# Expert rows of a mixture of experts scattered to (token, choice) places during the expert rounds, and the sums fed by plain loads

## The chip, the core and the metric

The kernel is one program on one core of a Trainium2 chip. Its engines are TensorE (PE in the profile, its weight loads PEld), VectorE (DVE), ScalarE (ACT), GpSimd (POOL) and SyncE (SP, which here only issues DMAs). The metric is the device time of one execution in microseconds; the median of three runs stands for the kernel.

## What is computed

The reference is one block with four parts on x of 4 x 256 tokens and 256 channels: a selective state-space scan over a context, a mixture of eight experts (two choices for each token), a cross attention with 32 heads of 8 channels, and a feed-forward part in block-shared 8-bit steps. The change lies in the second part and at the passage to the third:

```python
routing_weights = softmax_integer(xf @ w_gate.T)
top_w, top_i = jax.lax.top_k(routing_weights, 2)
top_w = top_w / top_w.sum(axis=-1, keepdims=True)
...
for e in range(E):
    h = jax.nn.silu(xf @ w1[e].T) * (xf @ w3[e].T)
    out = out + combine[:, e:e + 1] * (h @ w2[e].T)
...
k, v = jnp.split(ctx @ Wkv, 2, axis=-1)
q = apply_axial_rope(q, pos_map)
k = apply_axial_rope(k, ctx_pos_map)
```

For the inputs of the reference the eight experts get 468, 283, 213, 239, 206, 219, 232 and 188 rows. In tiles of 128 rows, each of one expert, that is 19 tiles (4, 3 and then 2 for each); the kernel always runs 23, so tiles 19 to 22 hold no row, and the last tile of each expert has empty slots behind its rows.

## The kernel before

A token's normalized row is stored to DRAM (`normed_rows`, two float16 halves in 1 KB, stored by `store_normed`). VectorE works out for each (token, choice) a slot among the 23 x 128 slots, and a product on TensorE (`token_mm`) turns that into the token of each slot (`token_of`, L1663); an empty slot gets 0. The signal `tokens_known` then starts the gathers.

**The rounds.** `expert_round` (L842) lets TensorE work on several tiles at once: transposes of the hidden rows of tile r-2, of the input rows of tile r, up products of tile r-1, down products of tile r-2. Engines run their instructions in the written order; a wait holds everything behind it on that engine. GpSimd gathers the rows of each tile with an indirect DMA (`gather_rows`, L511; twelve buffers, from tile 12 on three in turn), splits weights into halves between the first gathers (`split_piece`), and then turns K by its position, token tile by token tile, four linked instructions and one gather a turn (L537 to L549). VectorE multiplies the gated halves (`gate_h`, L1693), copies the down product of each tile into one of two buffers (`copy_down`, L1700, which waits for the store of the tile two before), and between these quantizes the two weights of the last part in four steps each (`quant_weights`, L1564 to L1602, at tiles 12 to 15 and 17 to 20). SP stores each tile's 128 KB to `expert_out` (`store_rows`, L450) and, on the way, loads the two weights that are quantized (`fw_raw`).

**The passage.** When all 23 stores have landed, GpSimd gathers for each of eight token tiles the row of each of its two choices (L557), into four pairs of buffers:

```python
for t in range(NT):
    need(pool, combined, t - 3)
    for s in range(2):
        pool.indirect_dma_start(
            gat[t % 4][s], None, expert_out,
            bass.IndirectOffsetOnAxis(ap=slots_i[:, s, t:t + 1].bitcast(U32), axis=0),
            ).then_inc(gathered[t % 4], 16)
```

VectorE adds both, weighted, to the residual (L1724, L1726), makes the low half of K for this token tile (`low_halves`, L1718, from ScalarE's float16 copy), and takes the statistics (L1405). After tile 3 it makes the moments of the first half and, after tile 4, normalizes that half (L1423); then the second half. ScalarE meanwhile clears the stack of V, casts K and V, takes the square roots (`deviation`, L1120), copies the two transposed weights (L1285, L1287) and the transposed activations (L1201). TensorE transposes each normalized half (L735) and projects the queries (`project_q`, L876), 8 matmuls after the first half and 24 after the second. Then the attention begins. SP loads the parameters of the late parts (`late_s`, L456, 1.5 MB) once the last down product is done.

## Time and profile before

| | before |
|---|---|
| median of 3 runs (lowest, highest) | 609.53 us (609.24, 609.65) |
| the profiled execution, its own time | 611.55 us |
| its span, first to last instruction | 609.7 us |
| PE busy, share of the span | 476.1 us, 78% |
| DVE busy | 405.3 us, 66% |
| ACT busy | 341.3 us, 56% |
| POOL busy | 280.1 us, 46% |
| mean granted TensorE clock, share of full speed | 0.901 |

The profile is taken in one execution. Busy shares are means over stages with different limits; what a stage is worth is read from the waits in that stage. A chain of waits leads from the last instruction back through whatever released it, and the engines' timelines show each instruction with the idle time before it and what ended that.

### The profile page before, as it was taken

The page shows a single profiled execution, that of the slowest core. Times are in us where ns is not written, and L with a number is a line of the kernel's source. Part 1 is how long each engine was busy: PE and PEld are TensorE (multiplying, and loading weights), DVE is VectorE, ACT ScalarE, POOL GpSimd, SP SyncE. Part 2 cuts the span into 40 slices and gives each one's busy share as a digit, 9 for nine tenths or more (in the row PEclk, how much of TensorE's full clock was granted, in tenths as well). Part 3 has the DMA queues.
Part 4 walks back from the last instruction along what each step waited for, and adds up shares of the span by engine and source line. Part 5 has one row for each costly group of instructions (what it writes and reads, how often), then busy time and mean ns, then how long its engine had stood idle before and what let it go on. Part 6 is the DMA issues. An engine that isn't in the chain of part 4 may idle for free.

```text
span 609.7 us, 9623 instructions
## 1 busy us (share of the span) xinstructions
PE 476.1 (78%) x3176; PEld 277.5 (46%) x3176; DVE 405.3 (66%) x588; ACT 341.3 (56%) x496; POOL 280.1 (46%) x274
## 2 busy tenths in 40 slices
PE   4363987788786899999999996178888888986565
PEld 1111323232254477777777775163333333742234
DVE  2869999999988212111533333756888884599995
ACT  1495788788857222223323226736999997116362
POOL 0001788888800899998654002758611112600042
PEclk9755999999996899999999999577999999997586
DMA  8900000000068611003122104300000000000001
GB/s 313 397 2 1 0 2 0 0 0 2 0 243 318 257 47 44 27 18 104 47 45 104 25 18 147 99 12 2 2 2 1 0 0 3 1 1 0 1 26 44
DMA packets 12229, 35.87 MB, mean 59 GB/s; under 512 B 1720, under 2 KB 8000, under 8 KB 10656
## 3 DMA queue, kind: packets, MB, share of 16 engines
q1 hardware_dynamic: 10320, 30.25, 13.3%
q0 software_dynamic: 1872, 5.11, 3.0%
q8 instruction: 25, 0.41, 0.3%
q14 instruction: 12, 0.10, 0.1%
HBM read 30.24 MB, written 5.11 MB: 58 GB/s over the span
## 4 chain that ended last, share of the span: by engine, by line
PE 46%; DVE 14%; ACT 6%; issue 4%; DMA 2%; POOL 2%; ACTq 0%; DVEq 0%; POOLq 0%
PE ps L815 14%; PE ps L837 10%; PE ps L925 4%; ACT work L1320 4%; PE ps L915 3%; PE ps L825 2%; POOL weights L557 1%; DVE weights L1764 1%; PE ps L910 1%; DMA weights<-expert_rows,slots 1%; DVE stats L1405 1%; PE ps L1102 1%; PE ps L1008 1%; DVE weights L1567 1%; PE ps L876 1%
## 5 line engine op out<-in xcount | busy, mean ns | idle before, releaser
L482 POOL TENSOR_TENSOR weights<-weights,work 128x1024 f32<-128x1024 f32 x31 | 73.2, 2360 | 74.8 <-DVE weights L1502 73.6
L815 PE MATMUL ps<-weights,work 128*128 x552 | 91.1, 320 | 0.6 <-ACT work L1237 0.5
L1764 DVE TENSOR_REDUCE weights<-ps 128x1024 f32 (+1 forms) x64 | 78.1, 1226 | 16.0 <-PE ps L910 15.9
L1693 DVE TENSOR_TENSOR work<-work,ps 128x704 f32<-128x704 f32 x23 | 20.4, 888 | 93.9 <-PE ps L815 89.3
L698 PE MATMUL ps<-weights,constants 128*128 128x512 f32 x128 | 62.7, 613 | 17.3 <-POOL weights L482 17.3
L1502 DVE TENSOR_TENSOR_SCAN weights<-weights,ps 128x1024 f32<-128x1024 f32 x32 | 73.2, 2286 | 2.8 <-ACT weights L1162 0.2
L1320 ACT ACTIVATE work<-ps 128x512 f32<-128x512 f32 x128 | 70.1, 601 | 8.3 <-PE ps L915 7.8
L815 PEld LDWEIGHTS ps<-weights,work 128*128 128x128 f16 x552 | 52.6, 97 | 32.3 <-issue 1.3
L837 PE MATMUL ps<-weights,work 128*128 x276 | 63.4, 379 | 0.7 <-ACT work L1250 0.7
L1248 ACT ACTIVATE work<-ps 128x384 f32<-128x384 f32 x23 | 11.3, 490 | 90.8 <-PE ps L825 90.8
L837 PEld LDWEIGHTS ps<-weights,work 128*128 128x128 f32 x276 | 51.5, 189 | 8.3 <-issue 1.0
L915 PE MATMUL ps<-work 32*128 32x256 f16 x256 | 35.9, 279 | 13.7 <-ACT work L1320 12.3
L600 POOL COPY work<-weights 128x256 f32 (+1 forms) x32 | 12.7, 400 | 71.0 <-PE ps L925 70.5
L698 PEld LDWEIGHTS ps<-weights,constants 128*128 128x128 f32 x128 | 22.2, 190 | 47.8 <-POOL weights L482 30.2
L1170 ACT ACTIVATE work<-ps 128x1024 f32<-128x1024 f32 x31 | 31.6, 1018 | 18.8 <-POOL weights L482 12.1
L1162 ACT ACTIVATE weights<-weights 128x1024 f32<-128x1024 f32 x32 | 36.3, 1136 | 5.5 <-DVE weights L1491 5.5
L1496 DVE TENSOR_TENSOR ps<-weights,ps 128x1024 f32<-128x1024 f32 x32 | 38.7, 1209 | 1.1 <-PE ps L676 1.0
L557 POOL DMA_INDIRECT weights<-expert_rows,slots x16 | 15.6, 977 | 46.6 <-DMA expert_rows<-work 42.0
L635 POOL TENSOR_TENSOR weights<-weights 128x256 bf16<-128x256 bf16 x6 | 7.2, 1197 | 62.9 <-ACT weights L1382 62.9
L925 PE MATMUL ps<-work 128*32 128x256 f32 x512 | 35.1, 393 | 0.0
L501 POOL TENSOR_TENSOR weights<-weights,mix_params 128x704 f16<-128x704 f32 x20 | 30.5, 1527 | 1.6
L1242 ACT ACTIVATE work<-ps 128x704 f32<-128x704 f32 x23 | 17.4, 757 | 24.7 <-PE ps L815 24.7
(266 smaller groups left out, 967.1 us busy)
## 6 DMA issues: line engine op xcount, KB each, us to landing
weights<-in_w SPq DMA_DIRECT2D x8, 1408.0 KB, 14.7
weights<-in_w SPq DMA_DIRECT2D x8, 768.0 KB, 9.4
expert_rows<-work SPq DMA_DIRECT2D x23, 128.0 KB, 1.7
work<-in_ffn_w SPq DMA_DIRECT2D x2, 1024.0 KB, 5.0
weights<-in_late SPq DMA_DIRECT2D x1, 1536.0 KB, 7.2
resid<-in_x SPq DMA_DIRECT2D x1, 1024.0 KB, 8.7
weights<-in_bc_select SPq DMA_DIRECT2D x1, 1024.0 KB, 10.8
normed_rows<-work SPq DMA_DIRECT2D x2, 512.0 KB, 8.0
```

The source lines that it names most:

```text
L482: nc.gpsimd.tensor_tensor(state[k % 4], state[k % 4], crow[k % 2], ALU.mult).then_inc(prod_done, 1)
L698: last = mm(ps[:, 6 + h, :], ident, state[k % 4][:, h * 512:(h + 1) * 512], start=False, stop=(n == NST - 1))
L815: last = mm(ps[:, 2 * m + h, 0:IC], xgt[b][:, (2 * px + k) * P:(2 * px + k + 1) * P], w13h[:, bass.ds(e, 1), m, k, h * IC:(h + 1) * IC, pw ...
L837: last = mm(ps[:, 7, 0:H], ht[b][:, j, :], w2s[:, bass.ds(e, 1), j, :].rearrange("p a n -> p (a n)"), start=(j == 0), stop=(j == KI - 1))
L915: return mm(ps[:, 4 + j % 2, t * L:(t + 1) * L], qkt[b][r, (2 + t) * P:(3 + t) * P], qkt[(b + 3) % TURN][r, 4 * P:6 * P], start=(t == 0), ...
L925: last = mm(ps[j * HS:(j + 1) * HS, 7, 0:L], vu[b % 2][:, t, j * HS:(j + 1) * HS], pexp[b % 2][:, (j * 2 + t) * L:(j * 2 + t + 1) * L], st ...
L1162: A(decay[k % 4], dts[:, d, :], ACT.Exp, scale=acoef[:, n + d * NST:n + d * NST + 1]) \
L1170: A(crow[k % 2], ps[:, 4:6, :], ACT.Copy).then_inc(c_copied, 1)
L1320: A(pexp[b % 2][:, 2 * j * L:2 * (j + 1) * L], ps[:, 4 + j % 2, :], ACT.Exp, scale=float(1.0 / np.sqrt(HD))).then_inc(exp_done, 1)
L1496: v.tensor_tensor(u_b, dtu[:, k // NST, :], u_b, ALU.mult).then_inc(drive_done, 1)
L1502: v.tensor_tensor_scan(state[k % 4], decay[k % 4], driven(k).rearrange("p a n -> p (a n)"), 0.0, ALU.mult, ALU.add).then_inc(scan_done, 1)
L1764: v.tensor_reduce(rows[:, 2 * half:2 * half + 2, :, 24], ps[:, 2 * half:2 * half + 2, :].rearrange("p j (t k) -> p j t k", t=2), AX.X, ALU ...
```

## The change

Each expert row is written to the place of its (token, choice) in a tensor of 1 + 2048 rows, so that the passage reads plain blocks. Row 0 takes the rows of empty slots. Token numbers are now 1 to 1024 for the first choice and 1025 to 2048 for the second: that is the destination of a slot (`dest_of`), and less 1024 its token (`token_of`, which costs one more linked instruction); `normed_rows` gets an extra row 0 for empty slots.

GpSimd is busy with weights until tile 9, so SP still stores tiles 0 to 8, to a tensor of their own (`early_rows`), and reloads each later (`reload_rows`) into two buffers that lie in the space of the second quantized weight; GpSimd scatters them (`scatter_old`). Tiles 9 to 22 it scatters from VectorE's buffers (`scatter_fresh`). Each scatter first waits until the one before it has landed. VectorE's copy of tile i waits for the scatter of tile i-2, and its last step on the second weight for all nine old ones. In the passage SP loads both choices of a token tile with one DMA (256 KB), and GpSimd makes the low halves of K, after the clearing of the stack of Q, which it starts without the sixteen gathers ahead of it. A few unused semaphores go.

```diff
@@ SP
-                    sp.dma_start(expert_out[i * P:(i + 1) * P, :], yrow[b]).then_inc(row_out[b], 16)
-                for i in range(SLOT_TILES):
+                    sp.dma_start(early_rows[i * P:(i + 1) * P, :], yrow[b]).then_inc(row_out[b], 16)
+                def reload_rows(j):
+                    sp.wait_ge(row_out[j % 2], 16 * (j // 2 + 1))
+                    need(sp, old_out[j % 2], 16 * (j // 2))
+                    sp.dma_start(old[:, j % 2, :], early_rows[j * P:(j + 1) * P, :]).then_inc(old_in[j % 2], 16)
+                for i in range(EARLY_TILES):
                     store_rows(i, i % 2)
...
                 sp.wait_ge(down_mm, SLOT_TILES)
                 sp.dma_start(late_s, late).then_inc(in_late, 16)
+                for b in range(2):
+                    sp.wait_ge(row_sent[b], 16 * sent_by(SLOT_TILES, b))
+                for j in range(2):
+                    sp.wait_ge(old_out[j], 16 * ((EARLY_TILES + 1 - j) // 2))
+                for t in range(NT):
+                    need(sp, combined, t - 3)
+                    sp.dma_start(gat[t % 4], expert_out[1:, :].rearrange("(s t p) h -> p t s h", s=2, p=P)[:, t]) \
+                        .then_inc(gathered[t % 4], 16)
@@ GpSimd
+            def scatter_rows(i, rows, done):
+                for sent in last_sent[-1:]:
+                    pool.wait_ge(sent, 16 * sum(1 for other in last_sent if other is sent))
+                last_sent.append(done)
+                pool.indirect_dma_start(
+                    expert_out, bass.IndirectOffsetOnAxis(ap=dest_of[:, i:i + 1].bitcast(U32), axis=0), rows, None) \
+                    .then_inc(done, 16)
...
+                gather_rows(HELD + TURNED + t)
+                scatter_fresh(EARLY_TILES + t)
                 rope_link(nc.gpsimd.tensor_tensor(a, k, cs, ALU.mult))
...
                 pool.wait_ge(k_roped, t + 1)
-                gather_rows(HELD + TURNED + t)
+                scatter_old(t)
+            scatter_fresh(EARLY_TILES + NT)
+            for j in range(NT, EARLY_TILES):
+                scatter_old(j)
+            for i in range(EARLY_TILES + NT + 1, SLOT_TILES):
+                scatter_fresh(i)
...
+            for t in range(NT):
+                dst = of_units(kst, t)
+                pool.wait_ge(cast_hi, 2 * t + 2)
+                nc.gpsimd.tensor_tensor(dst[:, :, :, 16:24], xn[:, t, :].rearrange("p (g j r) -> p g j r", g=8, r=HD),
+                                        dst[:, :, :, 0:8], ALU.subtract).then_inc(stacked, 1)
@@ VectorE
+                if m == 1 and step == 3:
+                    for j in range(2):
+                        dve.wait_ge(old_out[j], 16 * ((EARLY_TILES + 1 - j) // 2))
...
-            v.tensor_copy(token_of[:], ps[:, 7, 0:SLOT_TILES]).then_inc(tokens_known, 1)
+            link(v.tensor_scalar(far, ps[:, 7, 0:SLOT_TILES], T + 0.5, float(T), ALU.is_gt, ALU.mult))
+            v.tensor_tensor(token_of[:], ps[:, 7, 0:SLOT_TILES], far, ALU.subtract).then_inc(tokens_known, 1)
+            v.tensor_copy(dest_of[:], ps[:, 7, 0:SLOT_TILES])
...
-                need(dve, row_out[b], (i // 2) * 16 if isinstance(i, int) else (i - b) * 8)
+                if i - 2 < EARLY_TILES:
+                    need(dve, row_out[b], (i // 2) * 16)
+                else:
+                    dve.wait_ge(row_sent[b], 16 * sent_by(i - 1, b))
...
-                    low_halves(kst, xn[:, t, :], t, 2 * t + 2, 16)
```

How the instructions stand now, at three places. First GpSimd's loop in the rounds, one turn of it before (the gather of tile 15 and the turn that ends with that of tile 16; `work`, `rope_scratch` and `zeros` are the three buffers for gathered rows, `row_mm` counts the tiles that TensorE has transposed):

```order
L511 DMA work<-normed_rows,token_of_slot 128x512 [waits row_mm,k_roped]
L543 TENSOR_TENSOR mix_params<-normed,angles 128x256
L544 TENSOR_TENSOR constants<-normed,signed_sin 128x128 [waits rope_step]
L545 TENSOR_TENSOR constants<-normed,signed_sin 128x128 [waits rope_step]
L546 TENSOR_TENSOR normed<-mix_params,constants 128x256 [waits rope_step]
L511 DMA rope_scratch<-normed_rows,token_of_slot 128x512 [waits row_mm,k_roped]
```

and the same turn now:

```order
L542 DMA rope_scratch<-normed_rows,token_of_slot 128x512 [waits row_mm]
L571 DMA expert_rows<-work,dest_of_slot 2049x256 [waits old_out0,down_copied]
L594 TENSOR_TENSOR mix_params<-normed,angles 128x256
L595 TENSOR_TENSOR constants<-normed,signed_sin 128x128 [waits rope_step]
L596 TENSOR_TENSOR constants<-normed,signed_sin 128x128 [waits rope_step]
L597 TENSOR_TENSOR normed<-mix_params,constants 128x256 [waits rope_step]
L571 DMA expert_rows<-w_quant_t,dest_of_slot 2049x256 [waits row_sent0,old_in1,k_roped]
```

The gather stands ahead of the rotary work, and two scatters have come in: that of a fresh tile from `work`, that of an older one from the space of the weight (`w_quant_t`).

Second, GpSimd at the end of the rounds. Before, all of the gathers of the passage stood here (sixteen; the rows between repeat):

```order
L511 DMA rope_scratch<-normed_rows,token_of_slot 128x512 [waits row_mm,k_roped]
L557 DMA weights<-expert_rows,slots 128x256 [waits down_mm,row_out1,row_out0]
L557 DMA weights<-expert_rows,slots 128x256 x7
L557 DMA weights<-expert_rows,slots 128x256 [waits combined]
L557 DMA weights<-expert_rows,slots 128x256
L564 MEMSET weights 128x4096
```

and now, from the last older tile on:

```order
L571 DMA expert_rows<-w_quant_t,dest_of_slot 2049x256 [waits row_sent1,old_in0]
L571 DMA expert_rows<-work,dest_of_slot 2049x256 [waits old_out0,down_copied]
L571 DMA expert_rows<-work,dest_of_slot 2049x256 [waits row_sent0,down_copied]
L571 DMA expert_rows<-work,dest_of_slot 2049x256 [waits row_sent1,down_copied]
L611 MEMSET weights 128x4096 [waits down_mm]
L617 TENSOR_TENSOR weights<-normed,weights 128x8x4x8 [waits cast_hi,stack_ones]
L617 TENSOR_TENSOR weights<-normed,weights 128x8x4x8 [waits cast_hi] x7
L620 MEMSET weights 128x256 [waits vst_zero]
```

Five scatters of fresh tiles end the rounds, and the low halves stand between the two clearings. Third, SP from the last tiles on, before:

```order
L448 DMA work<-in_ffn_w 128x2048 [waits wquant]
L450 DMA expert_rows<-work 128x256 [waits down_copied] x9
L456 DMA weights<-in_late 128x3072 [waits down_mm]
L467 DMA out_x<-resid 128x256 [waits f2_done] x6
L467 DMA out_x<-resid 128x256 [waits f2_last] x2
```

and now:

```order
L474 DMA work<-in_ffn_w 128x2048 [waits wquant]
L463 DMA w_quant_t<-early_rows 128x256 [waits old_out0,row_out0]
L463 DMA w_quant_t<-early_rows 128x256 [waits old_out1,row_out1]
L479 DMA weights<-in_late 128x3072 [waits down_mm]
L486 DMA weights<-expert_rows 128x2x256 [waits old_out0,old_out1,row_sent1,row_sent0]
L486 DMA weights<-expert_rows 128x2x256 x3
L486 DMA weights<-expert_rows 128x2x256 [waits combined] x4
```

The late load has no store ahead of it, and the eight loads of the passage wait behind it for the last scatters.

## Rows read from the trace of the kernel before

**Rows 1.** VectorE in the rounds, timeline: start us, us, line, operation [idle before, releaser]

```profile
350.71 0.89 DVE L1693 TENSOR_TENSOR work<-work,ps 128x704 f32<-128x704 f32 x1 [4.12 <-PE ps L815]
351.52 2.28 DVE L1600 SCALAR_TENSOR_TENSOR w_quant_t<-work,dt_proj 128x2048 bf16<-128x2048 f32 x1
353.72 0.42 DVE L1700 TENSOR_SCALAR work<-ps 128x256 f32<-128x256 f32 x1
357.91 0.89 DVE L1693 TENSOR_TENSOR work<-work,ps 128x704 f32<-128x704 f32 x1 [3.77 <-PE ps L815]
360.50 0.42 DVE L1700 TENSOR_SCALAR work<-ps 128x256 f32<-128x256 f32 x1 [1.70 <-PE ps L837]
```

**Rows 2.** Chain of waits after the rounds: start us, us, engine or DMA

```profile
372.16 3.88 DMA expert_rows<-work
...
395.56 2.75 DMA weights<-expert_rows,slots
```

**Rows 3.** TensorE's timeline in the passage

```profile
396.69 3.45 PE L876 MATMUL ps<-weights 128*128 128x256 f32 x8 [0.78 <-ACT weights L1201]
402.42 1.35 PE L735 MATMUL ps<-constants,normed 128*128 128x128 f32 x8 [2.28 <-DVE normed L1423]
403.57 6.81 PE L876 MATMUL ps<-weights 128*128 128x256 f32 x24
```

**Rows 4.** VectorE's timeline ahead of the first gather

```profile
195.35 0.18 DVE L1663 CAST token_of_slot<-ps 128x23 int32<-128x23 f32 x1 [0.39 <-PE ps L774]
```

**Rows 5.** GpSimd's timeline: a gather beside VectorE, the loop, a low half of Q

```profile
197.88 1.96 POOL L511 DMA_INDIRECT rope_scratch<-normed_rows,token_of_slot  x1 [0.30 <-issue]
...
284.94 0.95 POOL L511 DMA_INDIRECT zeros<-normed_rows,token_of_slot  x1 [0.30 <-issue]
...
288.91 0.98 POOL L511 DMA_INDIRECT work<-normed_rows,token_of_slot  x1 [0.27 <-POOL normed L546]
...
292.92 0.98 POOL L511 DMA_INDIRECT rope_scratch<-normed_rows,token_of_slot  x1 [0.27 <-POOL normed L546]
...
411.23 0.67 POOL L590 TENSOR_TENSOR weights<-weights 128x256 f16<-128x256 f32 x1
```

**Rows 6.** DMA issues, last number us to landing; gathers issued at 318.93, 333.32, 197.88

```profile
weights<-expert_rows,slots POOLq DMA_INDIRECT x16, 2.8
...
zeros<-normed_rows,token_of_slot POOLq DMA_INDIRECT x1, 4.9
...
rope_scratch<-normed_rows,token_of_slot POOLq DMA_INDIRECT x1, 4.0
...
rope_scratch<-normed_rows,token_of_slot POOLq DMA_INDIRECT x1, 6.6
...
expert_rows<-work SPq DMA_DIRECT2D x23, 128.0 KB, 1.7
...
weights<-in_late SPq DMA_DIRECT2D x1, 1536.0 KB, 7.2
```

**Rows 7.** VectorE's timeline in the passage, token tile 0

```profile
380.45 0.49 DVE L1724 SCALAR_TENSOR_TENSOR resid<-weights,gate_weights,resid 128x256 f32<-128x256 f32 x1 [2.79 <-DMA weights<-expert_rows,slots]
380.98 0.48 DVE L1726 SCALAR_TENSOR_TENSOR resid<-weights,gate_weights,resid 128x256 f32<-128x256 f32 x1
381.38 0.42 DVE L1718 TENSOR_TENSOR weights<-normed,weights 128x256 f16<-128x256 f32 x1
381.71 0.42 DVE L1405 BATCH_NORM_STATS2 stats<-resid 128x6 f32<-128x256 f32 x1
```

**Rows 8.** ScalarE's timeline in the passage

```profile
385.81 1.28 ACT L1120 ACT_TABLE_LOAD   x1
...
390.24 1.92 ACT L1285 ACTIVATE w_quant_t<-ps 128x1024 bf16<-128x1024 bf16 x2
```

**Rows 9.** Windows of 1 us: window, us, PE busy, granted clock, DMA share, GB/s

```profile
403.00:404.00 1.00, 1.00 (x7) 0.56 0.00 0
...
406.00:407.00 1.00, 1.00 (x5) 0.74 0.00 0
```

More of the change, by code:

```diff
@@ L37 @@
 HELD = 12
+EARLY_TILES = 9
 TURNED = 3
@@ L124, in held_until, with sent_by @@
     return i - HELD + 1 if i < HELD + TURNED else i - TURNED + 1
+def sent_by(i, b):
+    return sum(1 for n in range(EARLY_TILES, i) if n % 2 == b)
 def unrolled(count, stages):
@@ L260, in build @@
         gathered = [sem(f"gathered{i}") for i in range(4)]
+        row_sent = [sem(f"row_sent{i}") for i in range(2)]
+        old_in = [sem(f"old_in{i}") for i in range(2)]
+        old_out = [sem(f"old_out{i}") for i in range(2)]
         combined = sem("combined")
@@ L302, in build @@
         fw_raw = c(2 * F)
+        old = w2q[:].rearrange("p a b -> p (a b)").bitcast(F32).rearrange("p (n h) -> p n h", n=4)
         c = Carve(work, xnt_at + 2 * T)
@@ L308, in build @@
         in_row = c(2 * NT * P, F16).rearrange("p (s r) -> p s r", s=2 * NT)
-        lane = c(1)
+        lane, lane_far = c(1), c(1)
+        far = c(SLOT_TILES)
         assert c.at <= xnt_at + H + 4 * P + 2 * I + 2 * KI * P
@@ L337, in build @@
         c = Carve(weights)
-        gat = [[c(H) for _ in range(2)] for _ in range(4)]
+        gat = [c(2 * H).rearrange("p (s h) -> p s h", s=2) for _ in range(4)]
         late_s = c(LATE_N)
@@ L1591, in quant_weights @@
                 _, _, inv, sc = fw_scr
+                if m == 1 and step == 3:
+                    for j in range(2):
+                        dve.wait_ge(old_out[j], 16 * ((EARLY_TILES + 1 - j) // 2))
                 if step == 0:
```

81 lines of the change are left out of this document (43 added, 38 removed).

## The prediction

> **What bounds the kernel now.** I read the chain of waits first, then the engines' timelines where it changes engine, then the landings of the DMAs. From 201 to 371 us the chain lies on TensorE: one tile of 128 expert rows every 7.2 us, as VectorE's products behind the up matmuls show (350.71 and 357.91 [rows 1]); TensorE has no idle time there, so other engines count only if they come late. After the last tile the chain leaves TensorE: the store of that tile (3.88 us from 372.16), then GpSimd's sixteen gathers, two for each token tile, the last one landing at 395.56 + 2.75 = 398.3 [rows 2], then VectorE's sums and normalization, TensorE's second transposes at 402.42 and the query projections behind them [rows 3]. The stretch from 372.1 to 402.4 is what the change can shorten: a GpSimd issue takes 0.95 and 0.30 before the next [rows 5], so two gathers hold the sums to one tile in 2.5 us.
>
> All sums are made in the profiled execution (span 609.7 us, its own time 611.55). The median of the three timed runs, 609.53, is 0.2 below the span and 2.0 below that own time, so I take what the sum gives off the median.
>
> **Start of the rounds: +0.2.** The token numbers need one more linked VectorE instruction ahead of the signal that starts the gathers; its neighbour took 0.18 us [rows 4], with its link 0.2. The first gather's landing starts the rounds, so all of it is on the path; the copy of the destinations comes behind the signal. The store of the extra row goes out ahead of the routing, and the constant for the far half is made there too. Bounds 0 to 0.4.
>
> **The rounds: 0, with a small margin.** Stores of the first nine tiles only change their target. From tile 9 on GpSimd scatters, and in the first eight of these rounds it also has one older tile to scatter. A turn of its loop was 4.01 us (288.91 to 292.92 [rows 5]): one gather and four rotary instructions. Two more DMA issues make 6.5. Each scatter also waits until the one before has landed. No row shows how long a scatter takes to land. A gather of 128 rows of 1 KB landed 2.8 us after its start, 0.95 of it issue; SP's store of 128 KB to the same memory landed in 1.7 [rows 6], issue included. Lower end 1.7; upper end a gather beside a long load, 6.6. I take 2.8, the same kind of instruction with the same row size. The Trainium skill, "DMA: Bandwidth & Descriptors" (Anatomy of one DMA), says that most of a DMA's fixed cost is the write receipt, heaviest where the target is HBM; by it a scatter would land later than a gather. The store to DRAM that landed sooner speaks against that, and I add nothing.
>
> With 2.8 a fresh tile's scatter waits about 0.45 for the older one (two issues lie between), and the older one never waits, as rotary work covers it. A turn is 6.95, below the round's 7.2: GpSimd keeps up. It starts late, free at 285.9 (284.94 + 0.95 [rows 5]), while tile 9 is copied by 281.8 (eleven rounds of 7.19 before tile 20's copy, 360.50 + 0.42 [rows 1]). So tile 9 goes out at 287.2 and lands at 290; VectorE's copy of tile 11, which needs that buffer, comes about 295.8. The narrowest place is another. The older tiles are reloaded into the space of the second quantized weight, so VectorE's last step on that weight, at 351.52 [rows 1], now waits for all nine scatters. The ninth lands at 287.2 + 8 x 6.95 + 2.95 + 2.8, about 348.5. Behind that wait stand 2.2 us of quantization and the copy of tile 19 (353.72), which TensorE needs only about 357.7, so it may come 3.6 late: deadline 355.1, margin 6.6. What eats it: slots without a row all write row 0. Reading one row 128 times cost gathers 4.0 instead of 2.8 [rows 6], 9 ns a slot (16 if all of the 4.9 is put down to it); the older tiles have 188 empty slots, 2 to 3. The 4.9 came beside the load of the second weight: 1 for that. And VectorE: the gather at 197.88 took 1.96 us where others took 0.95 [rows 5], while VectorE multiplied two SBUF tensors of 128x1032. VectorE has five steps of that kind beside GpSimd's loop, three like the 2.28 at 351.52 and two of half that, 9.1 in all. Part of it falls into GpSimd's own waits; I take 3, bounds 0 and 9.1. Together 6 of 6.6: no loss, barely.
>
> The Trainium skill, "SBUF — State Buffer" (SBUF: two separate sides), says that VectorE and GpSimd share one port pair as an exclusive lock, which a VectorE instruction with two SBUF inputs or in a 2-port mode holds to its end, and that GpSimd cannot write its DMA descriptors meanwhile. The 1.96 agrees. By it every overlap is paid in full: the first rival.
>
> **The end of the rounds.** *Scatter of tile 22.* Its copy is done at 372.1, GpSimd starts at 372.4. All slots of tiles 19 to 22 are empty, so I take the 4.0 of that tile's own gather. The late load of 1.5 MB, which SP issues a little earlier as no store stands ahead of it, runs beside it. Beside that load the last store took 3.9 [rows 2] for 1.7, beside other long loads a gather 6.6 for 2.8 [rows 6]: 2.2 to 3.8 more, I take 3.0. Landing at 379.4 (bounds 375.2, nothing added, to 383). *First load.* SP issues four loads of 256 KB, both choices of a token tile each. On the line between the 128 KB store (1.7) and the 1.5 MB load (7.2) [rows 6] that is 2.2, and 0.2 for SP to wake. The first sum starts at 381.8; before it was 380.45 [rows 7], so it comes later, not earlier. *The sums.* 0.53 from the first product to the second, 0.40 on, 0.13 for the new direct wait on the sum (what the link costs between the products), 0.34 for the statistics [rows 7]: 1.40 a tile instead of 2.5, since the low half (0.33) leaves VectorE. At the 5.5 us for 1.4 MB between the two DMAs above, 256 KB move in 1.0, and SP keeps up to four in flight: VectorE sets the pace. Four tiles and the moments end at 387.8; ScalarE's table load ended at 387.1 [rows 8] and holds nothing. The fifth tile, then the first half's normalization (1.6): 390.8. Three tiles, moments, deviation and the second normalization, 6.6: 397.4 against the 402.4 at which TensorE could start [rows 3]: **-5.0**.
>
> *Cover for the moved work.* GpSimd's eight low halves (0.67 each by the like instruction at 411.23 [rows 5], 0.75 with gaps) follow ScalarE's casts, which end ahead of the table load at 385.81 [rows 8], and are done by about 386; VectorE first needs four of them near 389. At twice that price the eight still end by 392, ahead of the second half, so the cover holds.
>
> *TensorE* transposes the first half at 390.8; ScalarE copies the two weights (1.9 each [rows 8]), then the transposes; the first projection (3.45 [rows 3]) runs from 393.4 to 396.8, just before the second half is ready. This chain is the floor: with all ahead of it early, ScalarE's 387.1 puts that end at 396.1, a gain of 6.3 at most.
>
> *Clock.* The 24 later projections took 6.8 [rows 3]: the granted clock was at 2.4 GHz, fell to 1.2 near 403.6, after TensorE had idled 2.28 us, and rose again near 406.7 [rows 9]. Now that idle time is about half a us. At full clock all 24 take 5.2 (eight took 3.45 at half clock, so 0.215 each), -1.6; all at half clock 10.3, +3.5. I take half of the gain, **-0.8**: that the clock stays up isn't shown.
>
> Sum: 0.2 - 5.0 - 0.8 = -5.6, so 604.1 in the span and **603.9** in the median.
>
> **Rivals.** *1. GpSimd falls behind in the rounds* (0.17). With VectorE's 9.1 us paid in full the ninth old tile lands at 348.5 + 9.1 + 2.5 + 1 = 361.1, 6 behind the deadline, and TensorE loses 6: 609.9. For it: the 1.96 row. Against it: GpSimd waits in part of each turn anyway. It decides from locks above 3.6, or scatters that land in over 3.1. Spread about its price: faster 0.06, same 0.05, slower 0.06.
>
> *2. Slower: writes to one row* (0.15). The 128 slots of an empty tile write the same 1 KB. If that is slower than reading it, tiles 19 to 22 queue, each behind the one before. Tile 19 is ready at 354.3. At 8.8 us a tile (6 over 2.8) the fourth lands at 390, the first sum starts at 392.5 instead of 381.8: 603.9 + 10.7 = 614.6. It turns the result at 7.6 us a tile, 37 ns a slot against the 9 to 16 of reads. The reads speak against it; no row shows such writes.
>
> *3. The loads don't do what they are for* (0.10): 256 KB in 1 KB rows take 2.5 us a tile, as two gathers did. The last sum starts at 381.8 + 17.5 = 399.3; before, at about 398.3, as its gather landed [rows 2]. Less one low half, with the 0.2 and no gain of clock: 610.4. Against it: 128 KB in such rows landed in 1.7.
>
> **Numbers.** About 0.2% (1.2 us) is what a measurement here can tell from no change. The forecast has 0.58, all of it faster. With rival 1 as split above, rival 2 slower and rival 3 as 0.02, 0.06, 0.02: faster 0.66, same 0.11, slower 0.23. The forecast's own range is 601.8 (the floor and full clock: -6.3 - 1.6 + 0.2) to 607.5 (landing at 383). The full range runs on over rivals 1 and 3 to 612.0; above it lies most of rival 2, and little below.
>
> **What would show it.** Right: rounds of 7.2 us to the end, no wait of VectorE's last quantization step over 3.6 us, tile 22's scatter landing near 379, sums 1.4 us apart from about 382, TensorE's second transposes near 397.5 and no fall of the clock behind them. Wrong: turns of GpSimd over 7.2 us, scatters of tiles 19 to 22 far slower than the others, or sums that wait for each load.

## Result and the profile after

The changed kernel takes **617.39 us** (median of 4 runs, 614.75 to 617.72) against 609.38 for the kernel before in the same comparison: ratio 1.0146, 95% interval 1.0102 to 1.0190 (the ratios are estimated from all comparable runs of both kernels on one chip, so they need not equal the quotient of two medians, 1.0131 here). It is slower, by 8 us where 5.6 less were forecast, and above the range.

The profiled execution has a span of 615.7 us (own time 617.51). Its page, busy time by engine:

```profile
PE 477.1 (77%) x3176; PEld 276.8 (45%) x3176; DVE 404.6 (66%) x582; ACT 341.1 (55%) x496; POOL 299.9 (49%) x289
```

The totals are those of before but for some 20 us more on GpSimd, which was the plan; nothing here says where 8 us went. The place shows when the time is cut at three events that both kernels have: VectorE's copy of tile 10, its copy of tile 22, and TensorE's first 128x512 products of the attention. From the first to the second are the **rounds**, from the second to the third the **passage**. VectorE's timeline after, the copies of the down products (L1761; start us, us, ..., idle before and its releaser):

```profile
328.48 0.42 DVE L1761 TENSOR_SCALAR work<-ps 128x256 f32<-128x256 f32 x1 [5.59 <-DMA expert_rows<-work,dest_of_slot]
...
335.65 0.42 DVE L1761 TENSOR_SCALAR work<-ps 128x256 f32<-128x256 f32 x1 [2.44 <-DMA expert_rows<-work,dest_of_slot]
...
343.93 0.42 DVE L1761 TENSOR_SCALAR work<-ps 128x256 f32<-128x256 f32 x1 [4.02 <-DMA expert_rows<-work,dest_of_slot]
...
352.43 0.42 DVE L1761 TENSOR_SCALAR work<-ps 128x256 f32<-128x256 f32 x1 [6.14 <-DMA expert_rows<-work,dest_of_slot]
352.77 0.88 DVE L1751 TENSOR_TENSOR work<-work,ps 128x704 f32<-128x704 f32 x1
362.77 2.29 DVE L1657 SCALAR_TENSOR_TENSOR w_quant_t<-work,dt_proj 128x2048 bf16<-128x2048 f32 x1 [9.13 <-DMA expert_rows<-w_quant_t,dest_of_slot]
364.98 0.42 DVE L1761 TENSOR_SCALAR work<-ps 128x256 f32<-128x256 f32 x1
...
382.87 0.42 DVE L1761 TENSOR_SCALAR work<-ps 128x256 f32<-128x256 f32 x1 [3.82 <-PE ps L890]
```

Before, the idle time ahead of such rows ended with a product of TensorE [rows 1]. Now five of them end with the landing of a scatter: four copies wait for their buffer (tiles 15 to 18), and the last quantization step waits 9.13 us for the ninth older tile. Tile 10's copy is at 288.62 in this profile (288.56 before), the last one at 382.87 instead of 371.71: the rounds take 94.25 us instead of 83.15, a loss of **11.1**. The two rows before, and the first one after:

```profile
288.56 0.42 DVE L1700 TENSOR_SCALAR work<-ps 128x256 f32<-128x256 f32 x1 [1.70 <-PE ps L837]
371.71 0.42 DVE L1700 TENSOR_SCALAR work<-ps 128x256 f32<-128x256 f32 x1 [3.82 <-PE ps L837]
```

```profile
288.62 0.43 DVE L1761 TENSOR_SCALAR work<-ps 128x256 f32<-128x256 f32 x1 [1.70 <-PE ps L890]
```

Not all of the 11.1 is waiting. TensorE, in these rounds, is busy for 86.4 us instead of 82.4 with as many products (521). Its down products before and after the long wait (timeline), and two windows of 1 us (PE busy, granted clock, DMA share, GB/s):

```profile
353.11 2.85 PE L890 MATMUL ps<-weights,work 128*128 x12 [0.89 <-DVE work L1761]
365.81 5.48 PE L890 MATMUL ps<-weights,work 128*128 x12 [5.25 <-DVE work L1761]
```

```profile
364.00:365.00 1.00, 0.00 (x0) 1.00 0.00 0
...
366.00:367.00 1.00, 1.00 (x3) 0.50 0.38 139
```

TensorE stood idle for 5.25 us, for the last quantization step and the copy behind it. Near 365.0, while it stood, the granted clock fell to 1.2 GHz; it rose again near 371.8, and in between twelve products took 5.48 us instead of 2.85. So some 7 of the 11.1 us are idle time of TensorE and 4.0 are slower products, a price of the long stop beyond its own length.

TensorE in the passage, to set beside [rows 3]:

```profile
406.24 3.52 PE L929 MATMUL ps<-weights 128*128 128x256 f32 x8 [0.78 <-ACT weights L1254]
409.89 1.10 PE L788 MATMUL ps<-constants,normed 128*128 128x128 f32 x8
410.82 5.35 PE L929 MATMUL ps<-weights 128*128 128x256 f32 x24
416.90 0.81 PE L988 MATMUL ps<-constants 128*128 128x512 f16 x3 [0.73 <-issue]
```

From the last copy to 416.90 are 34.0 us; before it was 39.4 (371.71 to 411.11). The row at 411.11:

```profile
411.11 0.81 PE L935 MATMUL ps<-constants 128*128 128x512 f16 x3 [0.73 <-issue]
```

So in this pair of profiles the passage gained 5.4, near the 5.8 that were forecast for it, and the rounds lost twice that. Why the rounds are late is seen on GpSimd, here two turns of its loop; in the second the gather, 2.21 us instead of 0.98, lies beside a product of VectorE:

```profile
288.72 1.00 POOL L571 DMA_INDIRECT expert_rows<-work,dest_of_slot  x1 [0.30 <-issue]
...
292.78 1.03 POOL L571 DMA_INDIRECT expert_rows<-w_quant_t,dest_of_slot  x1 [0.28 <-POOL normed L597]
294.11 0.98 POOL L542 DMA_INDIRECT rope_scratch<-normed_rows,token_of_slot  x1 [0.30 <-issue]
296.00 0.99 POOL L571 DMA_INDIRECT expert_rows<-work,dest_of_slot  x1 [0.91 <-DMA expert_rows<-w_quant_t,dest_of_slot]
...
300.83 1.01 POOL L571 DMA_INDIRECT expert_rows<-w_quant_t,dest_of_slot  x1 [1.00 <-DMA expert_rows<-work,dest_of_slot]
302.15 2.21 POOL L542 DMA_INDIRECT zeros<-normed_rows,token_of_slot  x1 [0.30 <-issue]
304.67 0.99 POOL L571 DMA_INDIRECT expert_rows<-work,dest_of_slot  x1 [0.30 <-issue]
```

The fresh scatters start at 288.72, 296.00 and 304.67: turns of 7.28 and 8.67. Eight turns, to 357.09, take 68.4 us, 8.55 each; TensorE's round is 7.2 and the forecast said 6.95. What a turn is made of, the chain of waits tells (start us, us, engine or DMA):

```profile
292.78 2.47 DMA expert_rows<-w_quant_t,dest_of_slot
296.00 4.07 DMA expert_rows<-work,dest_of_slot
...
322.71 5.67 DMA expert_rows<-work,dest_of_slot
329.16 3.08 DMA expert_rows<-w_quant_t,dest_of_slot
```

A scatter that starts at 292.78 has landed at 295.25, and GpSimd, which waits for it, starts the next at 296.00, some 0.7 later. The one at 322.71 goes out just behind SP's load of the second weight (322.40) and takes 5.67. The one at 296.00 takes 4.07, though its issue is as short as the others' (0.99) and no long load runs. The scatter of this tile takes 3.7 to 4.4 in eleven of the fifteen profiles with scatters, and 2.4 or 2.5 in the other four; the cause stays open. Of the 1.4 us by which the second turn is longer than the first, 0.8 lie ahead of the older tile's scatter, by this landing, and 0.6 behind it, by the gather beside the product.

### The profile page after: what moved, and what is told of

It reads as the page before. It is cut to its first block, busy times and chain, and to the rows that moved or that the text cites. A ratio compares the mean times of both kernels' runs of the same rounds, so it can differ in the third digit from the quotient of the medians.

```text
span 615.7 us, 9661 instructions
## 1 busy us (share of the span) xinstructions
PE 477.1 (77%) x3176; PEld 276.8 (45%) x3176; DVE 404.6 (66%) x582; ACT 341.1 (55%) x496; POOL 299.9 (49%) x289
## 4 chain that ended last, share of the span: by engine, by line
PE 20%; POOL 18%; DVE 16%; DMA 7%; issue 7%; ACT 6%; POOLq 0%; ACTq 0%; DVEq 0%
POOL weights L532 5%; PE ps L978 4%; ACT work L1373 4%; DMA expert_rows<-w_quant_t,dest_of_slot 3%; POOL weights L534 3%; DMA expert_rows<-work,dest_of_slot 3%; PE ps L968 3%; POOL mix_params L530 3%; POOL work L542 2%; PE ps L890 2%; DVE stats L1458 2%; DVE weights L1824 2%; PE ps L963 1%; POOL expert_rows L571 1%; PE ps L1155 1%
## 5 line engine op out<-in xcount | busy, mean ns | idle before, releaser
L751 PE MATMUL ps<-weights,constants 128*128 128x512 f32 x128 | 64.0, 624 | 17.3 <-POOL weights L513 17.3
L890 PE MATMUL ps<-weights,work 128*128 x276 | 66.5, 392 | 8.1 <-DVE work L1761 6.9
L890 PEld LDWEIGHTS ps<-weights,work 128*128 128x128 f32 x276 | 53.0, 196 | 17.8 <-issue 10.2
L1761 DVE TENSOR_SCALAR work<-ps 128x256 f32<-128x256 f32 x23 | 9.7, 424 | 49.1 <-PE ps L890 29.9
L532 POOL TENSOR_TENSOR weights<-weights,mix_params 128x704 f16<-128x704 f32 x20 | 30.5, 1527 | 1.6
L542 POOL DMA_INDIRECT work<-normed_rows,token_of_slot x13 | 14.4, 1107 | 32.7 <-DVE token_of_slot L1720 29.3
```

The costliest lines, as they stand in the source:

```text
L532: nc.gpsimd.tensor_tensor(chunks_h[:, i, :, 1], chunks[:, i, :], rounded_late, ALU.subtract) .then_inc(w_lo, 1)
L751: last = mm(ps[:, 6 + h, :], ident, state[k % 4][:, h * 512:(h + 1) * 512], start=False, stop=(n == NST - 1))
L890: last = mm(ps[:, 7, 0:H], ht[b][:, j, :], w2s[:, bass.ds(e, 1), j, :].rearrange("p a n -> p (a n)"), start=(j == 0), stop=(j == KI - 1))
```

## Experiments

The theory (A): GpSimd sends scatters one behind the other's landing; that chain is slower than TensorE's round because of 0.7 us to wake, VectorE's locks and a long load, and TensorE stops when VectorE waits for it; after the longest stop its clock falls too. Rivals are named in the expectations. All runs in one table; rounds and passage are of the one profiled execution, the time is the median, the ratio is to the kernel before on the same chip.

| run | rounds | passage | us | ratio, 95% |
|---|---|---|---|---|
| before (first profile) | 83.15 | 39.40 | 609.38 | |
| changed | 94.25 | 34.03 | 617.39 | 1.0146 (1.0102 to 1.0190) |
| step out of the rounds | 85.88 | 37.89 | 613.58 | 1.0074 (1.0043 to 1.0104) |
| no rotary work | 83.14 | 34.55 | 607.63 | 0.9996 (0.9965 to 1.0027) |
| no locks | 87.78 | 35.15 | 610.46 | 1.0018 (0.9982 to 1.0055) |
| no second load | 91.88 | 34.67 | 613.38 | 1.0088 (1.0045 to 1.0130) |
| no locks, no second load | 83.14 | 34.39 | 605.88 | 0.9961 (0.9936 to 0.9985) |
| one product ahead | 91.67 | 33.69 | 615.30 | 1.0119 (1.0086 to 1.0152) |
| rotary on VectorE | 83.81 | 34.03 | 609.32 | 1.0014 (0.9981 to 1.0048) |
| late load early | 93.70 | 31.82 | 615.43 | 1.0086 (1.0055 to 1.0117) |
| before, late load early | 83.14 | 41.29 | 609.19 | 1.0008 (0.9979 to 1.0038) |
| low halves on VectorE | 94.23 | 34.80 | 619.06 | 1.0179 (1.0140 to 1.0219) |
| rotary on VectorE, load early | 83.15 | 31.31 | 607.92 | 0.9994 (0.9959 to 1.0028) |
| the same again | 88.27 | 32.14 | 607.90 | 0.9982 (0.9949 to 1.0016) |
| before again | 83.14 | 35.83 | 607.62 | 0.9978 (0.9948 to 1.0008) |
| changed again | 94.82 | 34.94 | 616.98 | 1.0128 (1.0098 to 1.0157) |
| rotary on VectorE, load early, step out | 83.14 | 31.92 | 606.76 | 0.9960 (0.9929 to 0.9992) |
| one product ahead, load early, step out | 88.71 | 35.94 | 612.16 | 1.0060 (1.0027 to 1.0093) |

One run that suggests itself was not made: the scatters without the wait for the one before. Two scatters under way would race on row 0, where all empty slots write; the loads of the passage don't read that row. So the part of that wait in the loss is argued from the runs below and not shown by itself.

**The wait of the quantization step.**

```diff
-                    if 0 <= i - QUANT_FROM - 5 * m < 4:
+                    if 0 <= i - QUANT_FROM - 5 * m < 4 - m:
...
                 link(v.memset(kst.rearrange("p u t r -> p (u t r)").bitcast(U32), 0))
...
+                quant_weights(1, 3)
```

> Edit: the last step on the second quantized weight leaves the rounds and is done after them, so VectorE waits for no older tile's scatter inside a round. Theory A (GpSimd's chain of scatters, each of which waits for the one before, is slower than TensorE's round; 11 us lost in the rounds, of which the 9.1 us wait ahead of that step is only the last part, since the waits of the copies at 5.6, 2.4, 4.0 and 6.1 us came earlier): the waits of the copies stay, tile 19's copy comes near 360 instead of 365, the last copy near 378 instead of 383, 612.6 us (611 to 614). Theory B (that step's wait alone costs the time): all is won back, 606 us.

Measured 613.58. The waits of the copies stayed (6.18, 2.97, 4.12, 5.38, 5.67, 5.27 us), tile 19's copy came at 359.0, so theory B falls: the step's wait is where the delay ends last, and what makes it dearest, but not what makes it. The rounds gave back 8.4, more than expected: without the long stop TensorE's clock stays at 2.4 GHz to the end of the rounds, and it is busy for 83.4 us instead of 86.4. Nearly half of that was lost again in the passage. Its chain:

```profile
374.06 6.91 issue
381.82 4.07 DMA expert_rows<-work,dest_of_slot
385.91 2.59 DMA weights<-expert_rows
```

Tile 21's scatter, started at 374.60, now lies beside the late load, and tile 22's waits for it until 381.82. Shortening one part moved another under the load.

**GpSimd's turn without its own work.**

```diff
                 scatter_fresh(EARLY_TILES + t)
-                rope_link(nc.gpsimd.tensor_tensor(a, k, cs, ALU.mult))
...
-                pool.wait_ge(k_roped, t + 1)
                 scatter_old(t)
```

> Leaves out the rotary work on K in GpSimd's loop (K goes into the attention unrotated); gathers, scatters and waits stay. Theory A (the serial chain: a turn is two scatters, each landing in 2.5 us with 0.7 us to wake, and what doesn't fit beside them): a turn falls to about 6.4 us, below the round of 7.2, GpSimd catches up, the rounds end near 372 as before the change and the passage keeps its gain: 606 us (604 to 609). Theory C (only the time that VectorE locks GpSimd out costs): the locks hit gathers and scatters as much as before, 614 to 616 us. Theory E (scatters into DRAM, above all those of empty slots to one row, are what is slow): unchanged, 617 us.

Rounds of 83.14, all 11 back, and 607.63 us, as theory A said. E falls, since all scatters were there. C is not tested cleanly: VectorE's products were as before, but with a shorter turn they met fewer of GpSimd's instructions (two were lengthened, to 2.68 and 2.65 us, instead of six); the next run decides on it. A shorter turn is enough to win the rounds back.

**The locks.**

```diff
-                    link(v.tensor_tensor(raw, raw, inv.unsqueeze(2).broadcast_to([P, 64, BLK]), ALU.mult))
+                    link(v.tensor_reduce(raw, raw.unsqueeze(3), AX.X, ALU.max))
...
-                    v.scalar_tensor_tensor(out=dst, in0=raw, scalar=127.0,
...
+                    v.tensor_reduce(dst, raw.unsqueeze(3), AX.X, ALU.max).then_inc(wquant, 1)
```

> Leaves out the quantization of the two weights: in place of the products, the rounding and the last step stand reductions over one element with one input of like length. Theory A (locks are 6.5 us of the 11 that GpSimd loses, beside 0.7 us to wake for each scatter and 2.5 us of a load): no GpSimd instruction in the loop stretched to 2 us, turns of 7.3 us but for those beside the load, 611 us (609.5 to 613). Theory C (locks alone): all 11 come back, 606 us. Theory B or E: unchanged, 617 us.

610.46, rounds of 87.78: 6.5 of the 11.1, so C falls. Part of the 6.5 is TensorE's clock: busy for 84.4 us instead of 86.4, since the stop ahead of the twelve down products is 2.65 us instead of 5.25. GpSimd's timeline shows the gather that took 2.21 above:

```profile
295.72 0.99 POOL L571 DMA_INDIRECT expert_rows<-work,dest_of_slot  x1 [0.90 <-DMA expert_rows<-w_quant_t,dest_of_slot]
...
301.89 0.98 POOL L542 DMA_INDIRECT zeros<-normed_rows,token_of_slot  x1 [0.30 <-issue]
303.77 0.99 POOL L571 DMA_INDIRECT expert_rows<-work,dest_of_slot  x1 [0.90 <-DVE work L1759]
```

VectorE had a reduction of 2.28 us there (from 300.28), as long as the product it replaced. So the length of VectorE's instruction isn't what stops GpSimd; its kind is. One thing A missed: the turn from 295.72 to 303.77 is still 8.05 us and not 7.3, and one more is 8.08, each with a scatter that took 4.0 or 4.1 without a lock or a long load.

**The load.**

```diff
-                sp.dma_start(fw_raw, ffn_w2).then_inc(in_ffn2, 16)
+                sp.dma_start(fw_raw[0:1, 0:64], ffn_w2[0:1, 0:64]).then_inc(in_ffn2, 16)
```

> Leaves out the load of the second quantized weight, but for one row of 64 numbers (so that weight is wrong). Theory A (the scatter of tile 13 took 5.7 us to land beside that load instead of 2.5 and the copies behind it waited; about 2.7 of the 11 us): the wait of 5.6 us ahead of a copy falls to about 3, 614.7 us (613.5 to 616). Theory D (the contention of DMAs is what costs): 608 us or less.

613.38, rounds of 91.88: 2.4 back. The wait ahead of the next older scatter, 2.67 after tile 13's 5.67 us landing, is gone:

```profile
322.94 0.99 POOL L571 DMA_INDIRECT expert_rows<-work,dest_of_slot  x1 [1.02 <-DMA expert_rows<-w_quant_t,dest_of_slot]
...
327.00 1.00 POOL L571 DMA_INDIRECT expert_rows<-w_quant_t,dest_of_slot  x1 [0.28 <-POOL normed L597]
```

**Both left out.** The two edits above together.

> Leaves out the quantization of both weights, as in the run without locks, and the load of the second one. A check of the account of the rounds: 11.1 us lost, of which 6.5 came back without the locks and 2.4 without the load. Theory A (the delays add along one serial chain): about 2.2 lost, from tile 10's copy to the last 85.4 us (84 to 86.5), 607 to 609 us. Rival K (the delays overlap, or GpSimd is late in any case): 87 us or more of rounds, 610 us or more.

Not 2.2 but nothing is lost: rounds of 83.14, 605.88 us, below the kernel before. Theory A added wrongly: a delay counts only past a slack, so the last part of it costs nothing once the rest is gone. The step of the second weight and the copy of tile 19 behind it show how little was left:

```profile
353.47 2.29 DVE L1657 TENSOR_REDUCE w_quant_t<-work 128x2048 bf16<-128x2048 f32 x1 [2.95 <-DMA expert_rows<-w_quant_t,dest_of_slot]
355.67 0.41 DVE L1759 TENSOR_SCALAR work<-ps 128x256 f32<-128x256 f32 x1
```

The ninth older tile landed just ahead of 353.47, 65.9 us behind tile 10's copy (287.48 in this profile). The forecast had put it 59.9 behind and the deadline 66.5: the turns, 7.45 us in the mean here, took 6.0 of the margin of 6.6 with neither locks nor the load. The copy came 3.0 us late, of 3.6 allowed.

**The same work in another order.**

```diff
+                rope_link(nc.gpsimd.tensor_tensor(a, k, cs, ALU.mult))
                 scatter_fresh(EARLY_TILES + t)
-                rope_link(nc.gpsimd.tensor_tensor(a, k, cs, ALU.mult))
```

> Edit: in GpSimd's loop the first rotary product moves ahead of the fresh tile's scatter, behind the gather. The work is the same; only the cover of the landings changes (before, 1.3 us of gather stood behind the older tile's scatter and 3.0 us of rotary work behind the fresh one). Theory A (a turn is two landings of 2.5 us with 0.7 to wake, and whatever doesn't fit beside them): a quiet turn falls from 7.28 to about 6.5 us, below the round of 7.2, so the delays of locks and of the load are caught up in part; the rounds lose 2 to 4 instead of 11: 609 us (606 to 611). Theory G (a turn is the sum of its work and delays whatever the order, since GpSimd is short of time as such): 616 to 617 us.

A miss. The undisturbed turn fell to 6.62 (288.59 to 295.21) as meant, but eight turns still took 66.2 us, and the time was 615.30, between the two theories and nearer to G. What the quiet turn saved was used up in the turns with a lock, a slow landing or the load, 7.8 to 10.8 us long. Idle time of GpSimd that the new order removed may have been absorbing part of them; no run shows that by itself.

**The rotary work on VectorE.**

```diff
+            def rope_k(i, b):
+                t = i - 12
...
+                v.tensor_tensor(k, a, b, ALU.add).then_inc(k_roped, 1)
-            skewed(dve, SLOT_TILES, [(1, gate_h), (1, quants), (2, copy_down)], peel=SLOT_TILES)
+            skewed(dve, SLOT_TILES, [(1, gate_h), (1, quants), (2, copy_down), (2, rope_k)], peel=SLOT_TILES)
```

> Edit: the rotary work on K moves from GpSimd's loop to VectorE, behind its copy of a tile, for tiles 12 to 19. Theory A: GpSimd's turn is 6.4 us as without that work, VectorE, busy for 32 of the 83 us of rounds, has the room: rounds as before the change, 607 us (605 to 610). Theory F (VectorE's products, with two inputs in SBUF, lock GpSimd out for as much as GpSimd's own products took): 613 to 616 us.

Rounds of 83.81, as theory A said; 609.32, at the upper end of its range. GpSimd is still locked out at times (2.69 us for a scatter, 2.02 for a gather), but the turn has room for it.

**The late load sooner,** in the changed kernel and in the one before:

```diff
-                sp.wait_ge(down_mm, SLOT_TILES)
+                sp.wait_ge(up_mm, 2 * SLOT_TILES)
                 sp.dma_start(late_s, late).then_inc(in_late, 16)
```

> Edit: the late load of 1.5 MB is issued when the last up products are done instead of the last down products, some 4 us sooner. Theory A (the load beside the last scatter makes it land in 7.5 us instead of 3.1, and the sums wait for it): the load is half over when that scatter starts; tile 21's scatter takes some of the delay, the last one less; 614.5 us (613 to 616). Rival H (the delay moves to tile 21's scatter, which stands ahead of tile 22's, in full): 617 us.

> Edit: the kernel before, with the late load issued when the last up products are done, ahead of the last tile's store. Theory A: that store took 3.88 us beside the load instead of 1.7, and starts the gathers; with the load half over it takes 2 to 3: 608 us (607 to 609.5). Rival H: the load has the same bytes ahead of that store, no change, 609.5 us.

In the changed kernel A holds: the first sum starts 7.0 us after the last copy instead of 11.05, the passage is 2.2 shorter, 615.43. In the kernel before H holds: that store took 4.4, no gain (609.19).

**The low halves of K** back on VectorE:

```diff
-            for t in range(NT):
-                dst = of_units(kst, t)
...
                 if upto >= 3:
+                    low_halves(kst, xn[:, t, :], t, 2 * t + 2, 16)
                     dve.wait_ge(combined, t + 1)
```

> Edit: one part of the change undone, the low halves of K, from GpSimd back to VectorE between each sum and its statistics. Theory A (VectorE sets the pace of the passage, so each of the eight costs its 0.33 us): the passage grows by 2.6 us to 36.6, the sums 1.7 us apart instead of 1.4; 619.5 us (618.5 to 621). Rival J (their time lies in waits of VectorE for loads or for ScalarE): 617.4 us.

619.06, within A's range, but the passage was 34.80: 0.8 longer than in the first profile of the changed kernel and no longer than in its second (34.94), not 2.6. The sums are 1.58 apart instead of 1.37, so a low half costs 0.21 and not 0.33: without it the statistics start 0.51 us behind the second product's start, with it the low half starts 0.40 behind. VectorE's sums in the changed kernel, where GpSimd makes the low halves:

```profile
393.92 0.82 DVE L1785 SCALAR_TENSOR_TENSOR resid<-weights,gate_weights,resid 128x256 f32<-128x256 f32 x1 [5.10 <-DMA weights<-expert_rows]
394.78 0.78 DVE L1787 SCALAR_TENSOR_TENSOR resid<-weights,gate_weights,resid 128x256 f32<-128x256 f32 x1
...
395.93 0.47 DVE L1785 SCALAR_TENSOR_TENSOR resid<-weights,gate_weights,resid 128x256 f32<-128x256 f32 x1
...
397.30 0.47 DVE L1785 SCALAR_TENSOR_TENSOR resid<-weights,gate_weights,resid 128x256 f32<-128x256 f32 x1
```

The first tile's two products, beside GpSimd's low halves, take 0.8 instead of 0.48: some of the moved work comes back as longer instructions of VectorE. With the low halves on VectorE they take 0.48.

**A version to beat both.** Two of the edits, then each kernel once more, then a third edit.

> Edit: two edits of the runs before together, the rotary work on VectorE and the late load issued when the last up products are done. Theory A: the rounds end as before the change (83.8 us from tile 10's copy to the last, as with the rotary edit alone) and the passage falls by the 2.2 us that the early load alone gave: the span 2.2 below that of the rotary edit's profile, 607 us in the median (604.5 to 608.5). Rival I (with the rounds on time, the passage's end is set by ScalarE's chain ahead of its table load, not by the first load): no gain over the rotary edit, 609 us.

> The kernel before, unchanged, for a second profile beside the others. Theory A: rounds plus passage (tile 10's copy to the first matmul of the attention) take 122.5 to 124.5 us as in the profiles so far, and what differs between executions lies ahead of the rounds and behind the passage; ratio 1.000. Theory L (one execution's rounds and passage say little): more than 3 us away from that.

> The changed kernel, unchanged, for a second profile. Theory A: GpSimd's turns and waits repeat, rounds 93.5 to 94.5 us and passage 34 us, together 128 (127.5 to 129), ratio to before 1.012 to 1.016. Theory L: rounds or passage differ by more than 3 us.

> The version with the rotary work on VectorE and the early load, unchanged, against the kernel before on one chip. Its first profile had 114.5 us from tile 10's copy to the attention, 8 below the kernel before, but its median came out only 0.75 below. Theory A: the 114.5 repeat, and the median is 2 to 6 us below that of the kernel before. Theory L: rounds plus passage vary between executions by several us, the median within 1.5 us of the kernel before.

Two surprises. The kernel before did its passage in 35.83 here (theory A's 122.5 for rounds and passage becomes 119.0), and the version with two edits lost 5.1 us of rounds in its second profile (its rounds and passage 120.4 instead of 114.5): theory L in both. The changed kernel repeats nearly (94.82 and 34.94, together 129.8, 0.8 above A's range). The version's chain in that second execution:

```profile
316.99 8.00 DMA expert_rows<-work,dest_of_slot
325.03 0.71 issue
325.74 3.18 DMA expert_rows<-w_quant_t,dest_of_slot
328.96 0.70 issue
329.66 2.53 DMA expert_rows<-work,dest_of_slot
```

SP issued the second weight's load at 316.46, just ahead of a fresh scatter, which took 8.0. In the first execution GpSimd waited 4.0 us there for an older tile's scatter, which holds up no copy. So part of the gain came and went with what the load met, but not all of it: in the profile with the rotary edit alone the load met a fresh scatter too (7.3 us), and the rounds lost only 0.7. There that scatter started 29.0 us behind tile 10's copy; here it was 30.5, after two scatters that took 4.4 and 3.9 us with a short issue, the cause of which is open. And of the 5.1 us, 2.0 are TensorE's clock once more (busy 84.4 us instead of 82.4, behind the step's wait). Hence the third edit, and the same without VectorE's share:

> Edit: three together: the rotary work on VectorE, the late load early, and the last step on the second weight after the rounds. In the second profile of the version without the last of these the rounds took 88.3 instead of 83.2 us, because the load of the second weight met a fresh tile's scatter (7.5 us of wait) and that step then waited 6.6 us. Theory A: without that wait inside a round the rounds stay within 83 to 86 us in such an execution too, and the step costs at most 1 us in the passage, where VectorE waits for the first load: median 1 to 4 us below the kernel before, ratio 0.993 to 0.998. Rival M (the step's 2.3 us stand ahead of the first sum, or lock GpSimd out of the last scatter): no gain, 0.998 to 1.003.

> Edit: the rotary work stays on GpSimd, its first product ahead of the fresh scatter, the late load early, and the last step on the second weight after the rounds. Theory A (GpSimd's locks and the load still cost it 13 us over eight turns, but without the wait of that step VectorE only needs the fresh scatters in time): rounds 85 to 87 us instead of 94, passage 32 to 34; 609 us (607 to 612), about the kernel before. Rival K (GpSimd is late in any case and the wait moves to the copies): 612 us or more.

The first is faster than both kernels, by little: 606.76, ratio 0.9960 (0.9929 to 0.9992), rounds of 83.14 and a passage of 31.9. That is within A's range, but the interval reaches into M's, and it overlaps those of the version without the third edit (0.9994 and 0.9982). Nor does its profile show the third edit at work: the fresh scatter behind the load took 4.6 us, not 8.0, and the ninth older tile landed 66.4 us behind tile 10's copy, just in time, by the forecast's deadline of 66.5, for the step in its old place. So what the third edit is worth isn't shown. With the rotary work left on GpSimd it is K: 612.16, just past A's range, with rounds of 88.71; all copies from tile 17 on wait for scatters.

## Why the prediction was wrong

**The start of the rounds (+0.2)** can't be told: tile 0's copy is at 216.70 after and 216.63 before, but between 214.4 and 216.8 in the other profiles.

**"The rounds: 0, with a small margin" is the step that failed**; it lost 11.1 and 11.7 us in the two profiles. By its terms:
- The turn of 6.95 was 7.28 undisturbed, above the round at once. A scatter landed sooner than the 2.8 taken (2.5, the median of the four fresh ones between 286 and 321 us, one of which took 4.07), but I gave GpSimd 0.15 us from a landing to its next start, and it needs 0.7 (0.71 issue, above). With landings of 3.5 to 4.1 us that no term had, turns came to 7.45 in the mean even without locks and load, and took 6.0 of the 6.6 of margin; what the other terms ate had no room left.
- The locks were put at 3 of 9.1, "part of it falls into GpSimd's own waits". Five instructions of GpSimd were lengthened beside those steps, by 6.4 in all, and taking the locks out gave 6.5 back (2.0 of it TensorE's clock): twice what was taken, less than the upper bound.
- The second weight's load was put at 1 and gave 2.4; empty slots were put at 2 to 3 and cost less: the older tiles' scatters landed in 2.4 to 2.6 but for three (4.0 twice, with a lengthened issue, and 3.1), the all-empty tiles 19 to 21 in 3.1.
- The margin was taken at one place, the step's wait for the ninth old tile (forecast landing 354.5, measured 362.75). The waits begin four rounds earlier, at the copies' two buffers.
- A stop of TensorE was priced at its own length. The stop of 5.25 us also took the clock down, and slower products made 4.0 of the 11.1.

The two rules of the Trainium skill come out differently. "SBUF — State Buffer" (SBUF: two separate sides), on the lock that keeps GpSimd from writing descriptors, agrees: 2.21 us for a gather beside a product, 0.98 beside a reduction as long. The Trainium skill's rule is narrower there than the prediction told it: for a VectorE instruction with two SBUF inputs it names only GpSimd operations that read SBUF, and of the descriptors it speaks beside VectorE's 2-port modes. The Trainium skill, "DMA: Bandwidth & Descriptors" (Anatomy of one DMA), says that the write receipt is heaviest on HBM; the order that I took from it, a scatter later than a gather, is not what these rows show: 2.5 against 2.8, as I had weighed it.

**The end of the rounds (-5.0) and the clock (-0.8)** look right in the first pair of profiles and less so in the second. Tile 22's scatter landed 7.50 after its start (7.0 taken), a load of 256 KB took 2.8 for the first and 3.1 in the median (2.2 taken), the sums were 1.37 apart (1.40). No run shows the 0.2 for SP to wake: the load is issued at 391.09, where the landing ends at 391.07. The second transposes came 27.0 us after the last copy instead of 30.7: -3.7 for the -5.0. But the profile before had caught a slow last store, 3.88 us [rows 2]; in its second profile it took 1.72, the same distance was 28.8, against 26.75: -2.1.

The clock's term came true in one pair only: the 24 projections took 6.81 and 5.35 before, 5.35 and 5.69 after. In the first profile before, the fall lies at 403.1 rather than 403.6, behind an idle time of 2.28; in the second, 2.02 of idle time brought none. In the changed kernel the clock was still at 1.2 GHz in the first projections and rose only near 409.4 (411.6 in its second profile), so there was no high clock for the short idle time to keep. All fifteen profiles with scatters have 5.34 to 5.69, the kernel before also 7.48 with the early load, so some of the gain may be the change's; three profiles of the kernel before don't settle it.

Together the passage gained 5.4 in one pair and 0.9 in the other. Rounds and passage differ by +5.7 and +10.8, mean 8.3, near the 8.0 of the medians. That the first pair came so close to the forecast of the passage was luck in part.

**Rivals.** The first, GpSimd falling behind, is what happened, in its own words, at 11 instead of 6 (4.0 of it the clock, which it left out); it had a chance of 0.17, of which only 0.06 stood under slower. The second falls (3.1 us for an all-empty tile, not 8.8), the third too (loads don't pace the sums). Of the things named to watch, turns over 7.2 us and a wait of the quantization step over 3.6 are what showed it wrong.

## What to carry to other kernels

A serial chain on a side engine that is to fit under a round needs its margin counted with the time from each landing to the engine's next start, and with the locks and long transfers nearer their upper bounds than their middle; when the sum of small terms comes to 6 of 6.6, the likeliest outcome is late, not just in time. Look for the first buffer that such a chain releases, not only for the last wait, and price a long stop of TensorE with the clock that it loses. One profiled execution is one sample: a term read off a store or a clock in it deserves a second profile before it is priced.

## What the runs showed of the hardware

- GpSimd goes on 0.70 to 0.71 us after the landing of its own indirect DMA, in the chains above, against 0.28 behind its own last instruction and 0.30 between two DMAs.
- A scatter of 128 rows of 1 KB lands in 2.4 to 2.6 us alone, 3.1 when all rows go to one place, mostly 5.2 to 8.0 (once 4.6) beside a load of 1 MB and up to 7.6 beside one of 1.5 MB. Some took 3.6 to 4.4 with a short issue and no long load beside them; why stays open.
- The slowing works both ways: beside a GpSimd product, VectorE's products of 0.48 us took 0.8.
- In a stop of 5.25 us TensorE's granted clock fell to 1.2 GHz; it rose some 6 us after the products had begun again, and twelve of them took 5.48 us instead of 2.85. After a stop of 0.89 us it stayed at 2.4 GHz.
